# Cross-attention K-stack copies issued by SyncE instead of GpSimd, one step per head group

**Profiler page.** One profiled execution on the slowest core, in us unless ns is written; L12 is line 12 of the kernel. 1 busy time (PEld: TensorE's weight loads), 2 busy tenths in 40 slices (PEclk: granted clock), 3 DMA queues, 4 the chain that ended last, 5 costly groups with the idle time before them and its releaser, 6 DMA issues. The chain is left out here.

```text
span 1634.5 us, 30734 instructions
## 1 busy us (share of the span) xinstructions
PE 1460.7 (89%) x10430; PEld 1014.4 (62%) x10430; DVE 1168.1 (71%) x2116; ACT 900.2 (55%) x1704; POOL 630.4 (39%) x917
## 2 busy tenths in 40 slices
PE   7999998989899999679999988888865899999996
PEld 3555554559899999423344433333344899999996
DVE  4666552554768888378778758888848688888884
ACT  1455454123246766136666687878812576776673
POOL 6444530010226655455444445466113132332221
PEclk7799999997899999769999999999986999999998
DMA  5222220231249887443223232223033677878882
GB/s 161 55 51 59 55 47 2 65 100 36 98 133 254 245 239 204 115 96 60 58 42 59 63 62 59 56 67 76 3 104 113 217 229 235 246 231 241 246 232 43
DMA packets 104409, 194.49 MB, mean 119 GB/s; under 512 B 30432, under 2 KB 55904, under 8 KB 101312
## 3 DMA queue, kind: packets, MB, share of 16 engines
q1 hardware_dynamic: 70720, 153.18, 29.9%
q0 software_dynamic: 33024, 38.97, 13.5%
q10 hardware_dynamic: 512, 0.40, 0.1%
HBM read 135.76 MB, written 18.61 MB: 94 GB/s over the span
## 5 line engine op out<-in xcount | busy, mean ns | idle before, releaser
L805 ACT ACTIVATE l1a_sb_probs<-l1a_s_ps,l1a_sb_kmax 128x512 f32<-128x512 f32 x256 | 172.5, 707 | 26.6 <-DVE l1a_sb_kmax L738 25.8
L738 DVE TENSOR_REDUCE l1a_sb_kmax<-l1a_s_ps 128x1 f32<-128x512 f32 x256 | 160.7, 677 | 34.2 <-PE l1a_s_ps L930 33.3
L703 DVE TENSOR_REDUCE l1a_sb_mx<-l1a_s_ps 128x2 f32<-128x1024 f32 x128 | 153.4, 1218 | 38.6 <-PE l1a_s_ps L889 38.5
L811 ACT ACTIVATE l1a_sb_probs<-l1a_s_ps 128x1024 f32<-128x1024 f32 x128 | 130.1, 1024 | 80.2 <-PE l1a_s_ps L930 79.8
L585 POOL DMA_DIRECT2D l1a_sb_kst<-l1a_sb_hi x252 | 124.6, 498 | 101.7 <-PE l1a_s_ps L930 96.4
L930 PEld LDWEIGHTS l1a_s_ps<-l1a_sb_qst,l1a_sb_kst 49*128 49x128 f32 (+1 forms) x512 | 48.7, 190 | 168.8 <-issue 96.8
L703 DVE TENSOR_REDUCE l0a_sb_mx<-l0a_s_ps 128x2 f32<-128x256 f32 (+3 forms) x128 | 103.7, 821 | 69.6 <-PE l0a_s_ps L902 67.7
L2019 PE MATMUL l1m_g_ps<-l1m_sb_rows_hi,l1m_sb_hi 128*128 128x256 f32 x512 | 146.8, 287 | 0.0
L2019 PE MATMUL l1m_g_ps<-l1m_sb_rows_hi,l1m_sb_lo 128*128 128x256 f32 x512 | 145.3, 284 | 0.0
L2019 PE MATMUL l1m_g_ps<-l1m_sb_rows_lo,l1m_sb_hi 128*128 128x256 f32 x512 | 145.2, 284 | 0.0
L930 PE MATMUL l1a_s_ps<-l1a_sb_qst,l1a_sb_kst 49*128 49x512 f32 (+1 forms) x512 | 126.2, 502 | 18.4 <-ACT l1a_sb_probs L805 16.5
(11 more groups left out here) (409 smaller groups left out, 3992.8 us busy)
## 6 DMA issues: line engine op xcount, KB each, us to landing
l1m_sb_raw<-in_l1m_w SPq DMA_DIRECT2D x92, 512.0 KB
l0m_sb_raw<-in_l0m_w SPq DMA_DIRECT2D x72, 512.0 KB
l1m_sb_raw<-in_l1m_w SPq DMA_DIRECT2D x23, 1024.0 KB
l1a_sb_qst<-l1a_sb_hi SPq DMA_DIRECT2D x256, 32.0 KB, 2.2
l1a_sb_kst<-l1a_sb_hi POOLq DMA_DIRECT2D x252, 32.0 KB, 2.0
l0a_sb_qst<-l0a_sb_hi SPq DMA_DIRECT2D x128, 32.0 KB, 2.3
l1a_sb_qst<-l1a_sb_lo SPq DMA_DIRECT2D x128, 32.0 KB, 2.1
l1a_sb_kst<-l1a_sb_lo POOLq DMA_DIRECT2D x126, 32.0 KB, 2.1
```

The source lines that it names most:

```text
L703: dve.tensor_reduce(mx[:, g, qt, 2 * p:2 * p + 2], buffer("A", b, g, j)[:, :, 0:last], AX.X, ALU.max).then_inc(a_max.sem, 1)
L738: dve.tensor_reduce(kmax[:, n % 4, e:e + 1], buffer("S", b, g, j)[:, e, :], AX.X, ALU.max, negate=True).then_inc(kmax_done.sem, 1)
L805: ins = act.activation(probs[:, n % 8, e, :], at[:, e, :], ACT.Exp, bias=kmax[:, n % 4, e:e + 1], accum_out=zsum[:, n % 4, e:e + 1])
L811: act.activation(probs[:, n % 8, :, c0:T], at[:, :, c0:T], ACT.Exp, scale=SCALE).then_inc(exp_done.sem, 1)
```

**Timings so far.**

| | us |
|---|---|
| median of 3 runs | 1631.46 (1628.01 to 1636.28) |
| the profiled execution | 1636.28 |
| its span | 1634.5 |
| TensorE busy | 1460.7 (89%) |
| VectorE busy | 1168.1 (71%) |
| ScalarE busy | 900.2 (55%) |
| GpSimd busy | 630.4 (39%) |
| cross-attention stage, read from the timeline | about 950 to 1190 |

**Reference program.**

```python
    # L1 attention: 16 heads of 16
    qkv = x @ W_qkv.T + b_qkv
    att = jnp.einsum('bthd,bshd->bhts', q, k) / math.sqrt(hs)
    att_prob = jax.nn.softmax(att, axis=-1)
    att_v = jnp.einsum('bhts,bshd->bthd', att_prob, v)
...
    # L1 cross-attention: K and V come from the context; softmax over the queries (axis=2)
    q = (input @ Wq + bq).reshape(b, tq, H, D).transpose(0, 2, 1, 3)
    kv = (encoded_features @ Wkv + bkv).reshape(b, tk, 2, H, D).transpose(2, 0, 3, 1, 4)
    scores = jnp.einsum('bhqd,bhkd->bhqk', q, k) / math.sqrt(D)
    attn = jax.nn.softmax(scores, axis=2)
    out = jnp.einsum('bhqk,bhkd->bhqd', attn, v)
```

**Patch.** In the second attention block SyncE issues the K copies of the batches that follow a cross batch (5, 6 and 7), behind the Q copies of the same group, and counts them in semaphores of their own. All other K copies stay on GpSimd. The step `KEYS` of one head is gone: the twelve K copies of a group are issued in one run in the step `STACK`, at the place in the schedule where the Q copies stand (for group 0 of a self-attention slot, slot 1 instead of slot 3; in cross slots at slots 0, 19 and 27 instead of one head in each of the slots 0 to 3 and 19 to 30). In slot 0 of a cross batch `STACK` of group 3 now stands ahead of the steps `LN2` and `CTX` of the next batch. For batch 0, group 0, ScalarE goes on issuing a part, under the name `STACK`.

```diff
--- before.py
+++ after.py
@@ -97,11 +97,6 @@
     for _ in range(n):
         pe.matmul(at, const["ones_b"][:, :], const["ones_b"][:, :].unsqueeze(1).to_broadcast([P, T // P, P]),
                   start=True, stop=True)
-
-
-def keys(b, g):
-    for head in range(GH):
-        yield "KEYS", b, g, head
 
 
 def self_slot(kinds, b, g):
@@ -143,10 +138,8 @@
                 yield "CTX", nxt, 0, 0
             if g >= 2 and nxt is not None:
                 yield "STACK", nxt, g - 1, 0
-                yield from keys(nxt, g - 1)
             if g == 0 and b:
                 yield "STACK", b, NG - 1, 0
-                yield from keys(b, NG - 1)
             if has_last:
                 yield "PV", *last, NT - 2
         if j == 2:
@@ -171,10 +164,8 @@
         if nxt is not None and j in products:
             yield "PREP", nxt, products[j], 0
             yield "EVAC", nxt, products[j], 0
-        if j == 1 and g == 1 and nxt is not None:
+        if j == 3 and g == 1 and nxt is not None:
             yield "STACK", nxt, 0, 0
-        if j == 3 and g == 1 and nxt is not None:
-            yield from keys(nxt, 0)
         if j == 6 and g == 3 and nxt is not None:
             yield "V", nxt, 0, 0
         if g == 0 and b and j in (1, 3, 5):
@@ -203,11 +194,11 @@
         if at - 1 in outs:
             yield "ADD", *outs[at - 1]
         if at == 0:
+            yield "STACK", b, NG - 1, 0
             if nxt is not None:
                 if not turned:
                     yield "LN2", nxt, 0, 0
                 yield "CTX", nxt, 0, 0
-            yield "STACK", b, NG - 1, 0
         if at == 19 and nxt is not None:
             yield "STACK", nxt, 0, 0
             yield "STACK", nxt, 1, 0
@@ -239,10 +230,6 @@
             yield "OUT", *outs[at]
         if at in products:
             yield "PREP", nxt, products[at], 0
-        if at < GH:
-            yield "KEYS", b, NG - 1, at
-        if at >= 19 and nxt is not None and at < 19 + 3 * GH:
-            yield "KEYS", nxt, *divmod(at - 19, GH)
 
 
 def attention_schedule(kinds):
@@ -255,18 +242,15 @@
         if 2 <= use < 6:
             yield "LO", 0, use, 0
         if use == 3:
-            for g in range(2):
-                yield "STACK", 0, g, 0
-                yield from keys(0, g)
+            yield "STACK", 0, 0, 0
+            yield "STACK", 0, 1, 0
     yield "V", 0, 0, 0
     for j in range(2 * NT):
         yield "A", 0, 0, j
     yield "M", 0, 0, 0
     yield "STACK", 0, 2, 0
-    yield from keys(0, 2)
     yield "V", 0, 1, 0
     yield "STACK", 0, 3, 0
-    yield from keys(0, 3)
     yield "V", 0, 2, 0
     yield "V", 0, 3, 0
     for b in range(len(kinds)):
@@ -373,6 +357,7 @@
         stacked = [sem(f"stacked{p}") for p in range(NPAIR)]
         kstacked = [sem(f"kstacked{p}") for p in range(NPAIR)]
 
+        kstacked_sp = [sem(f"kstacked_sp{p}") for p in range(NPAIR)] if has_cross else None
         q_scaled = sem("q_scaled")
         kfirst = [sem(f"kfirst{p}") for p in range(2)]
         row_in = [sem(f"row_in{g}") for g in range(NG)]
@@ -460,10 +445,17 @@
 
         STACKED = 6 * 16
 
+        def by_sp(b):
+            return b > 0 and kinds[b - 1] == "cross"
+
         def kstack_in(eng, b, p):
-            eng.wait_ge(kstacked[p], (b + 1) * STACKED - (STACKED // 2 if p < 2 else 0))
-            if p < 2:
-                eng.wait_ge(kfirst[p], STACKED // 2)
+            if by_sp(b):
+                eng.wait_ge(kstacked_sp[p], (b - B) * STACKED)
+            else:
+
+                eng.wait_ge(kstacked[p], (b + 1) * STACKED - (STACKED // 2 if p < 2 else 0))
+                if p < 2:
+                    eng.wait_ge(kfirst[p], STACKED // 2)
 
         def stacks_wait(eng, b, i):
 
@@ -513,6 +505,14 @@
                     for e in range(2):
                         for n, source in enumerate((hi, lo, hi)):
                             sp.dma_start(in_stack(qst, p, e, n), in_part(source, i, p, e)).then_inc(stacked[p], 16)
+                if by_sp(b):
+                    hi_done.wait(sp, b, i + 1)
+                    lo_done.wait(sp, b, i + 1)
+                    for p in (2 * g, 2 * g + 1):
+                        for e in range(2):
+                            for n, source in enumerate((hi, hi, lo)):
+                                sp.dma_start(in_stack(kst, p, e, n), in_part(source, i + 1, p, e)
+                                             ).then_inc(kstacked_sp[p], 16)
 
             def rows(b, g, _):
 
@@ -574,15 +574,17 @@
                 pool.tensor_tensor(xs, xs, part(b)["bo"][:, :].unsqueeze(1).to_broadcast([P, NT, D]), ALU.add
                                    ).then_inc(x_biased.sem, 1)
 
-            def stack(b, g, head):
-                p, e, i = 2 * g + head // 2, head % 2, 2 * (g // 2) + 1
-                if b == 0 and g == 0 and e:
+            def stack(b, g, _):
+                if by_sp(b):
                     return
+                i = 2 * (g // 2) + 1
                 hi_done.wait(pool, b, i)
                 lo_done.wait(pool, b, i)
                 s_ready.wait(pool, b - 1, 8 * g + 7)
-                for n, source in enumerate((hi, hi, lo)):
-                    pool.dma_start(in_stack(kst, p, e, n), in_part(source, i, p, e)).then_inc(kstacked[p], 16)
+                for p in (2 * g, 2 * g + 1):
+                    for e in range(1 if b == 0 and g == 0 else 2):
+                        for n, source in enumerate((hi, hi, lo)):
+                            pool.dma_start(in_stack(kst, p, e, n), in_part(source, i, p, e)).then_inc(kstacked[p], 16)
 
             def v_group(b, g, _):
                 if kinds[b] == "cross":
@@ -621,7 +623,7 @@
                 pool.tensor_tensor(at, at, part(b)["bv"][:, :].unsqueeze(1).to_broadcast([P, 2, D]), ALU.add
                                    ).then_inc(v_added.sem, 1)
 
-            run({"LN1": ln, "LN2": bias, "KEYS": stack, "V": v_group, "W": scale_v, "EVAC": add_bias})
+            run({"LN1": ln, "LN2": bias, "STACK": stack, "V": v_group, "W": scale_v, "EVAC": add_bias})
 
         @block.vector
         def _(dve):
@@ -784,9 +786,9 @@
                         act.dma_start(qst[64 * (i % 2) + 48:64 * (i % 2) + 49, 2 * g + i // 2, :].bitcast(F32),
                                       mT[i:i + 1, g, :].bitcast(F32)).then_inc(row_in[g], 16)
 
-            def first_stack(b, g, head):
-
-                if b or g or head:
+            def first_stack(b, g, _):
+
+                if b or g:
                     return
                 hi_done.wait(act, b, 1)
                 lo_done.wait(act, b, 1)
@@ -827,7 +829,7 @@
                 out_ready.wait(act, b, -1)
                 act.activation(oT[:, pair, :], m_ps[:, :], ACT.Copy).then_inc(oT_copied.sem, 1)
 
-            run({"EVAC": prep, "S": exps, "O": copy_o, "M": negate_rows, "N": copy_back, "KEYS": first_stack})
+            run({"EVAC": prep, "S": exps, "O": copy_o, "M": negate_rows, "N": copy_back, "STACK": first_stack})
 
         @block.tensor
         def _(pe):
```

**After the run.** Change in run time: +1.0%.

| | before | after |
|---|---|---|
| median, us | 1630.98 (1628.01 to 1636.28) | 1649.44 (1644.80 to 1650.86) |
| ratio | | 1.0105 (95% interval 1.0072 to 1.0138) |
| span of the profiled execution, us | 1634.5 | 1648.7 |

What follows compares the result with a forecast made beforehand. SyncE's issue queue was taken to bind cross batches 5 to 7: three batches of 53.2 us and two 9.2 us links make 178 us, landing the last K copy 2.4 us late; about 1634 us, range 1625 to 1644.

Steps and rivals of the forecast that it cites:

- the K copies outside cross batches 5 to 7 are only regrouped: Everywhere but cross batches 5 to 7, the K copies were taken as merely regrouped, at no cost.
- TensorE's waits for GpSimd's scaled values vanish: In the second block's cross-attention, moving 144 issues off GpSimd ends TensorE's waits; up to 14.5 us could come back.
- SyncE's queue becomes a chain that binds: Cross batches 5 to 7: 53.2 us of issues per batch, 9.2 us links through the context load, 178 us in all.
- the time is set by when the last K copy has landed: Last cross batch: last K copy lands at 1176.6 us, its matmul started at 1174.25 before; 2.4 us lost.
- The way to the other side: Cross batches: SyncE issues faster without GpSimd's transfers, most of 14.5 us returns, 1620 us; faster by over 0.5% given 0.12.

**Why the prediction was wrong.**

The forecast was 1634 us, in a range of 1625 to 1644; measured were 1649.4 us against 1631.0, 18.5 us or 1.05% slower.

**The cause is late copies in SyncE's queue, in three parts.** First, the Q copies for the next batch's group 0 moved behind the copies of the row maxima. Alone, in the kernel before, this cost 10.2 us. Second, the context load of a cross batch stands behind 24 issues of SyncE, and TensorE waits 19.7 us for it in two stretches. With the Q copies put back early, putting the load ahead as well took the time from 1637.0 to 1631.0 us, so 6.0. Third, what stays with both orders restored is 3.3 us: SyncE then has 96 issues a batch, some 62 us by its groups of 7.7 us, where a batch took 58. Leaving out 16 of the 96 took the time to 1616.9 us, 10.6 below the kernel before.

The three come to 19.5 us against the 18.5 measured, but they don't simply add. Each is uncertain by 3 to 4 us, and what an order costs depends on the rest: putting only the Q copies back in the changed kernel brought 7.5 us by the ratios, and putting only the load ahead, with the Q copies still late, brought 0.2 us by the ratios and 4.2 by the times.

**That the K copies outside cross batches 5 to 7 are only regrouped, priced at nothing: the step that failed most.** It was a misreading of the diff: the step that issues the Q copies of group 0 moved too, from slot 1 to slot 3 of the self-attention slots. TensorE waits 2.75 us for these copies in the first batch of the second layer, and runs slow behind the wait: a projection takes 2.94 us instead of 1.98, and the stretch grows from 14.0 to 18.6 us. The first layer loses as much, 4.7 us. The same stretch of the later self-attention batches is as long as before, but the hand-over to the first cross batch lost 1.2 us more (32.5 us against 31.3). It took 32.5 to 33.8 us in the profiles of all four kernels with late Q copies, and 31.3 in those of all four with early ones. The regrouping itself cost nothing there: with the Q copies put back early, the second layer's self-attention took 238.9 us from its first to its last transpose of row maxima, against 238.8 before.

**That TensorE's waits for GpSimd's scaled values vanish: right.** They fell from 14.5 to 2.1 us.

**That SyncE's queue becomes a chain that binds, through the context load: right.** The forecast had the load of the last batch land at 996.4 + 53.2 + 9.2 + 53.2 + 4.0 = 1116.0 us; the projection that needs it started at 1123.0. The chain began 3.7 us late, its two runs of seven groups were 0.8 us longer each, and its link (load, K projection and split) was 10.8 us, not 9.2, since the projection takes 3.5 us at a granted clock of 0.59 where the forecast had 2.0.

**That the time is set by when the last K copy has landed: the second step that failed.** The last K copy didn't set the end; the compute behind the second wait did. The copy was issued at 1183.9 us and took some 2 us to land, and the scores that need it started at 1188.6, without a wait for it. Between that K projection and the scores of the last batch's group 3 lay 1174.25 - 1108.74 = 65.5 us before, but the forecast left only 1176.6 - 1116.0 = 60.6 for them. With its own landing time the forecast should have been 1116.0 + 65.5 = 1181.5 us for that matmul, a loss of 7.3 and not 2.4. Measured: from the projection to the last output projection 83.1 us after and 83.8 before, no speed-up, and the cross stage 10.0 us longer.

**The way to the other side, that faster issues give most of the 14.5 us back: the condition did not come, and the size was about right.** SyncE took 0.633 us for an issue, as before. With a sixth of its issues left out and both orders restored the kernel was 10.6 us faster than before.

The profiles leave one difference without a cause: the marks of TensorE were 2.9 us late behind the first layer's attention and 2.1 us early at the start of the second layer, across code that is unchanged. These are single profiles, and no run here settles it.

On the issuing engine, the Trainium skill's page "DMA: Bandwidth & Descriptors" (section "Issuing engines are not separate DMA queues") says that issuing from several engines saves only the sequencer's issue time, "which is usually small relative to the DMA itself". The trace agrees with the first half: a copy landed in some 2 us from either engine, and what the move took off GpSimd, 69 us, was issue time. The second half holds for one copy (0.63 us of issue against 2.1 us to land). For 96 in a row the measurement decides otherwise: their landings overlap and their issues don't, and the 62 us of issue bind.

**What to carry to other kernels.**

A queue of issues is an engine like any other: before work moves to it, count its issues per period, multiply by the time of one, and compare with the period. Here 62 us against 58 leaves no room, and a load behind 24 issues of that queue was 10 us late. Then put the copy that the next compute waits for first in the queue, and check in the diff which step moved relative to its neighbours for each engine, since all run one schedule. When a chain of transfers feeds compute, the end is the latest wait plus all compute behind it, not the last transfer.

**What the runs showed that was not expected.**

- An issue of the same 32 KB copy takes longer on SyncE (0.633 us) than on GpSimd (0.484 us), with landings alike (2.2 and 2.0 us). The first figure is back to back, from start to start; the second is the length of one issue, and in a run of twelve they start 0.48 us apart. The Trainium skill's page "DMA: Bandwidth & Descriptors" (section "SWDGE vs HWDGE vs iDMA") calls the hardware path (issued by SyncE or ScalarE) faster in setup than the software path of GpSimd; in this trace SyncE is the one held longer by each issue.
- Twelve or 24 issues in a run on GpSimd, which also computes what TensorE waits for, are far worse than three in each slot: 54.7 us of TensorE waits for scaled values against 14.5, and a cross stage of 250.5 us against 205.7. The whole took 1682.4 us against 1627.8, of which some 10 are the late Q copies.
- A wait can be paid twice: around the first wait of some 10 us the granted clock was 0.68, and the projection behind it took 3.5 us where 2.0 are usual. A wait of 10 us isn't needed for this: with both orders restored the projection took 3.75 us behind a wait of 2.0, and the kernel before has one of 3.78 us (at 1005.03 us) with no idle stretch of over 0.93 us in the 7 us ahead of it.
